# Expert tiles of 128 rows in place of 256, with the operands of the first product exchanged

### What is the reference?

```python
def _L0_ffn_ref(x, W1, b1, W2, b2, Wr, br):
    B, S, D, F, E = (4, 512, 256, 1024, 8)
    logits = x @ Wr + br
    idx = jnp.argmax(logits, axis=-1)
    probs = jax.nn.softmax(logits, axis=-1)
    gates = jnp.take_along_axis(probs, idx[..., None], axis=-1)[..., 0]
    ...
    for ei in range(e):
        h = jax.nn.gelu(xf @ W1[ei] + b1[ei], approximate=False)
        y = h @ W2[ei] + b2[ei]
        mask = (idxf == ei).astype(xf.dtype)
        out = out + y * (gf * mask)[:, None]
...
x = x + _L0_xattn_ref(_layernorm(x, axis=-1), ctx_1024, ctx_1024, ...)
x = x + _L0_ffn_ref(_layernorm(x, axis=-1), ...)
x = x + _L1_xattn_ref(_layernorm(x, axis=-1), ctx_1024, ctx_1024, ...)
x = x + _L1_ffn_ref(_layernorm(x, axis=-1), ...)
```

### What does the change do?

Tiles have 128 rows, 2048/128 + 7 = 23 of them, and are unrolled. The first product has the turned rows loaded and streams W1 in two halves of 512 columns, so its result has rows on the partitions. VectorE copies it out of PSUM, TensorE turns it in eight blocks of 128x128, and ScalarE's Gelu reads those. The second product is as before with one row block. TensorE's order is: turn the hidden of tile n, first product of n+1, turn the rows of n+2, second product of n. Each tile still loads its expert's W1, W2 and biases; rows, W1 and the rest are each loaded as soon as their own last reader is done.

```diff
-CT = 256
-TT = CT // P
+CT = P
 TILES = B * S // CT + E - 1
...
-            with sp.Fori(0, TURNS - 1) as i:
-                for r in range(RING):
-
-                    y_ready.wait(sp, i, r + 1)
-                    load_rows(i + 1, r)
-                    load_weights(i + 1, r)
+            for n in range(TILES - RING):
+
+                sp.wait_ge(turned, n + 1)
+                load_rows(n + RING)
+                sp.wait_ge(h_full, HALVES * (n + 1))
+                load_first(n + RING)
+                sp.wait_ge(y_ready, n + 1)
+                load_second(n + RING)
...
+            for n in range(TILES):
+                for c in range(FC):
+                    if c % (FC // HALVES) == 0:
+                        act.wait_ge(ht_full, HALVES * n + c // (FC // HALVES) + 1)
+                    if c == 0:
+                        act.wait_ge(w2_in[n % RING], 48 * (n // RING + 1))
+                    act.activation(hidden[:, n % 2, c, :], p_ht[:, c, :], ACT.Gelu, bias=b1[:, n % RING, c:c + 1])\
+                       .then_inc(h_ready, 1)
...
+            def copy_hidden(n):
+                for half in range(HALVES):
+                    dve.wait_ge(h_full, HALVES * n + half + 1)
+                    dve.tensor_copy(h_rows[:, n % 2, S * half:S * (half + 1)], p_h[:, HALVES * (n % 2) + half, :])\
+                       .then_inc(h_copied, 1)
+
+            def add_bias(n):
+                dve.wait_ge(h_used, n + 1)
+                if n:
+                    dve.wait_ge(y_stored, 16 * n)
+                dve.tensor_tensor(y[:, n % RING, :], p_y, b2[:, n % RING, :], ALU.add).then_inc(y_ready, 1)
...
-                            for k in range(DC):
-                                mm = pe.matmul(p_h[:, c % 4, 0:CT], w1[:, r, k, P * c:P * (c + 1)],
-                                               rows_t[:, r % 2, k, :], start=(k == 0), stop=(k == DC - 1))
...
-                            for t in range(TT):
-                                mm = pe.matmul(p_y[:, t, 0:D], hidden[:, d % 4, P * t:P * (t + 1)], w2[:, r, d, :],
-                                               start=(d == 0), stop=(d == FC - 1))
...
+            def first_product(n):
+                pe.wait_ge(w1_in[n % RING], 16 * (n // RING + 1))
+                pe.wait_ge(rows_t_ready, n + 1)
+                if n >= 2:
+                    pe.wait_ge(h_copied, HALVES * (n - 1))
+                for half in range(HALVES):
+                    for k in range(DC):
+                        mm = pe.matmul(p_h[:, HALVES * (n % 2) + half, :], rows_t[:, n % 2, k, :],
+                                       w1[:, n % RING, k, S * half:S * (half + 1)], start=(k == 0), stop=(k == DC - 1))
+                    mm.then_inc(h_full, 1)
+
+            def turn_hidden(n):
+                if n:
+                    pe.wait_ge(h_ready, FC * n)
+                for c in range(FC):
+                    if c % (FC // HALVES) == 0:
+                        pe.wait_ge(h_copied, HALVES * n + c // (FC // HALVES) + 1)
+                    mm = pe.transpose(p_ht[:, c, :], h_rows[:, n % 2, P * c:P * (c + 1)], ident[:])
+                    if (c + 1) % (FC // HALVES) == 0:
+                        mm.then_inc(ht_full, 1)
+
+            def second_product(n):
+                pe.wait_ge(w2_in[n % RING], 48 * (n // RING + 1))
+                if n:
+                    pe.wait_ge(y_ready, n)
+                for d in range(FC):
+                    pe.wait_ge(h_ready, FC * n + d + 1)
+                    mm = pe.matmul(p_y, hidden[:, n % 2, d, :], w2[:, n % RING, d, :],
+                                   start=(d == 0), stop=(d == FC - 1))
+                mm.then_inc(h_used, 1)
+
+            turn_rows_in(0)
+            turn_rows_in(1)
+            first_product(0)
+            for n in range(TILES):
+                turn_hidden(n)
+                if n + 1 < TILES:
+                    first_product(n + 1)
+                if n + 2 < TILES:
+                    turn_rows_in(n + 2)
+                second_product(n)
```

More of the change, by code:

```diff
@@ L40 @@
 FC = FF // P
-CT = 256
-TT = CT // P
+CT = P
 TILES = B * S // CT + E - 1
 RING = 3
-assert TILES % RING == 0
 class Count:
@@ L735, in mixture_attention1 @@
         STEPS_OF = B * S // CT
-        TURNS = TILES // RING
-        ZERO_PARTS = 5
+        HALVES = FF // S
+        ZERO_ROWS = 6 * P
+        ZERO_PARTS = -(-TILES * CT // ZERO_ROWS)
         HD = H1 * DK
@@ L766, in mixture_attention1 @@
         v_rows = v[:].rearrange("p g t d -> p (g t d)")
-        e_rows = v_rows[:, 0:RING * TT * D].rearrange("p (r t d) -> p r t d", r=RING, t=TT)
-        rows_t = o_raw[:].rearrange("p a (c n) -> p a c n", c=DC)
+        e_rows = v_rows[:, 0:RING * D].rearrange("p (r d) -> p r d", r=RING)
+        rows_t = o_raw[:, :, 0:DC * CT].rearrange("p a (c n) -> p a c n", c=DC)
         small = o_raw[:].rearrange("p a n -> p (a n)")
@@ L774, in mixture_attention1 @@
             small[:, P * i:P * (i + 1)].rearrange("p (t e) -> p t e", e=E) for i in range(1, 6))
-        tile_id, past = (small[:, P * i:P * i + TILES * E].rearrange("p (t e) -> p t e", e=E) for i in range(6, 8))
-        hidden = probs[:, NT].rearrange("p i (c n) -> p (i c) n", n=CT)
+        tile_id, past = (small[:, P * i:P * i + TILES * E].rearrange("p (t e) -> p t e", e=E) for i in (6, 3))
+        h_rows = o_norm[:, 0:4].rearrange("p (b a) n -> p b (a n)", b=2)
+        hidden = o_norm[:, 4:8].rearrange("p (b a) (c n) -> p b (a c) n", b=2, n=CT)
         small_2 = probs[:, NT].rearrange("p i n -> p (i n)")
@@ L782, in mixture_attention1 @@
                           for at in (5 * N_TILES * E, 5 * N_TILES * E + E * STEPS_OF))
-        yb = sb("yb", [P, RING * (TT + 1) * D])
-        y = yb[:, 0:RING * TT * D].rearrange("p (r t d) -> p r t d", r=RING, t=TT)
-        b2 = yb[:, RING * TT * D:RING * (TT + 1) * D].rearrange("p (r d) -> p r d", r=RING)
+        yb = sb("yb", [P, PAIRS * D])
+        y, b2 = (yb[:, RING * D * i:RING * D * (i + 1)].rearrange("p (r d) -> p r d", r=RING) for i in range(2))
         wo = yb[:, 0:PAIRS * D].rearrange("p (a d) -> p a d", d=D)
@@ L825, in mixture_attention1 @@
         p_h = p_s[:].rearrange("p a i n -> p (a i) n")
-        p_y = p_mo[:, M_BANKS - 1:M_BANKS + 1, :]
-        p_t = p_m[:, 0, :].rearrange("p (c n) -> p c n", c=DC)
+        p_y = p_mo[:, 3, 0:D]
+        p_t = p_mo[:, 0, 0:DC * CT].rearrange("p (c n) -> p c n", c=DC)
+        p_ht = p_mo[:, 1:3, :].rearrange("p a (c n) -> p (a c) n", n=CT)
         p_l = p_m[:, 1, 0:N_TILES * E].rearrange("p (t e) -> p t e", e=E)
-        p_rank, p_rank_sum = p_y[:, 0, 0:N_TILES * E], p_y[:, 1, 0:N_TILES * E]
+        p_rank, p_rank_sum = p_mo[:, 2, 0:N_TILES * E], p_mo[:, 3, 0:N_TILES * E]
         cleared, e_filled, e_consts, e_loaded = sem("cleared"), sem("e_filled"), sem("e_consts"), sem("e_loaded")
@@ L836, in mixture_attention1 @@
         slots_ready, owner_ready, scattered = sem("slots_ready"), sem("owner_ready"), sem("scattered")
[L837 to L845, removed]
+        rows_in, w1_in, w2_in = ([sem(f"{k}_in{r}") for r in range(RING)] for k in ("rows", "w1", "w2"))
+        turned, rows_t_ready = sem("turned"), sem("rows_t_ready")
+        h_full, h_copied, ht_full = sem("h_full"), sem("h_copied"), sem("ht_full")
+        h_ready, h_used, y_ready, y_stored = sem("h_ready"), sem("h_used"), sem("y_ready"), sem("y_stored")
         gathered = [sem(f"gathered{u}") for u in range(B)]
@@ L946, in _ @@
             sp.wait_ge(e_filled, 1)
[L947 to L954, removed]
+            for at in range(0, TILES * CT, ZERO_ROWS):
+                n = min(ZERO_ROWS, TILES * CT - at)
+                sp.dma_start(A["x_slots"][at:at + n, :].rearrange("(p r) d -> p (r d)", p=P),
+                             zeros[:, 0:n // P * D]).then_inc(cleared, 16)
@@ L955, in load_weights, with load_first, load_second @@
+            def load_first(n):
+                r = n % RING
+                e = sp.value_load(owner[0:1, n:n + 1], min_val=0, max_val=E - 1)
                 sp.dma_start(w1[:, r, :, :], A["L0_w1"][bass.ds(e, 1)].rearrange("o p c f -> p (o c) f"))\
-                  .then_inc(w_in[r].sem, 16)
+                  .then_inc(w1_in[r], 16)
+            def load_second(n):
+                r = n % RING
+                e = sp.value_load(owner[0:1, n:n + 1], min_val=0, max_val=E - 1)
                 sp.dma_start(b1[:, r, :], A["L0_b1"][bass.ds(e, 1)].rearrange("o p c -> p (o c)"))\
-                  .then_inc(w_in[r].sem, 16)
+                  .then_inc(w2_in[r], 16)
@@ L968, in _, with load_rows @@
+            def load_rows(n):
+                sp.dma_start(e_rows[:, n % RING, :], A["x_slots"][n * CT:(n + 1) * CT, :])\
+                  .then_inc(rows_in[n % RING], 16)
             sp.wait_ge(owner_ready, 1)
-            for r in range(RING):
-                load_weights(0, r)
+            for n in range(RING):
+                load_first(n)
+                load_second(n)
```

(59 more changed lines are left out.)

### What does the profiler show before the change?

One profiled execution on the slowest core, in us unless ns is written; L12 is line 12 of the kernel. 1 busy time (PEld: TensorE's weight loads), 2 busy tenths in 40 slices (PEclk: granted clock), 3 DMA queues, 4 the chain that ended last, 5 costly groups with the idle time before them and its releaser, 6 DMA issues. The chain is left out here.

```text
span 1637.9 us, 19061 instructions
## 1 busy us (share of the span) xinstructions
PE 1447.4 (88%) x6088; PEld 833.6 (51%) x6088; DVE 885.2 (54%) x1674; ACT 494.5 (30%) x618; POOL 450.9 (28%) x255
## 2 busy tenths in 40 slices
PE   5989899899536898986799999999999999997897
PEld 2335344343335777873344445444554446435786
DVE  5666676757520000003657664766466664686776
ACT  2443434435102222221133332333222332340221
POOL 2000000000231000004054453445344453472443
PEclk8999999999858999998799999999999999998999
DMA  6521223210346454525655552555525555520001
GB/s 164 146 39 20 41 30 52 39 27 14 114 165 196 152 185 159 177 80 123 111 82 80 81 84 42 78 91 78 78 39 90 77 83 71 78 87 20 1 1 52
DMA packets 63022, 136.15 MB, mean 83 GB/s; under 512 B 11600, under 2 KB 22224, under 8 KB 58352
## 3 DMA queue, kind: packets, MB, share of 16 engines
q1 hardware_dynamic: 60224, 127.26, 37.3%
q0 software_dynamic: 2736, 8.13, 1.5%
HBM read 58.55 MB, written 12.06 MB: 43 GB/s over the span
## 5 line engine op out<-in xcount | busy, mean ns | idle before, releaser
L1106 POOL TENSOR_TENSOR a_probs<-a_probs 128x1024 f32<-128x1024 f32 x128 | 304.9, 2382 | 387.8 <-PE a_p_mo L1734 387.3
L1182 ACT ACTIVATE a_probs<-a_p_s 128x1024 f32<-128x1024 f32 x160 | 164.0, 1025 | 341.8 <-PE a_p_s L1720 341.7
L424 DVE CUSTOM_DVE_ANT_0 a_scratch<-a_p_m,a_bias_q 128x512 bf16<-128x512 f32 x256 | 163.1, 687 | 76.8 <-PE a_p_m L579 76.7
L1398 DVE TENSOR_REDUCE a_max_ctx<-a_p_mo 128x1 f32<-128x512 f32 x256 | 161.6, 684 | 73.8 <-PE a_p_mo L1691 73.8
L334 ACT ACTIVATE a_probs<-a_p_s 128x1024 f32<-128x1024 f32 x128 | 130.6, 1025 | 139.7 <-PE a_p_s L604 139.2
L579 PE MATMUL a_p_m<-a_k_stack,a_q_stack 127*128 127x512 f32 x256 | 127.9, 542 | 14.1 <-DVE a_mx L424 7.0
L1734 PE MATMUL a_p_mo<-a_probs,a_v 128*64 128x512 f32 x512 | 139.0, 621 | 0.0
L1607 PE MATMUL a_p_s<-a_o_raw,a_w 128*128 128x256 f32 x480 | 123.3, 391 | 13.8 <-DVE a_o_raw L1327 13.8
L1719 PE MATMUL a_p_s<-a_q_hh,a_k_hl 128*128 128x512 f32 x256 | 128.9, 503 | 0.0
L1332 DVE TENSOR_TENSOR a_yb<-a_p_mo,a_yb 128x512 f32<-128x512 f32 x15 | 10.4, 692 | 218.4 <-PE a_p_mo L1616 218.4
L1616 PE MATMUL a_p_mo<-a_w,a_probs 128*128 128x256 f32 x480 | 118.7, 380 | 0.6 <-ACT a_probs L1158 0.6
(11 more groups left out here) (207 smaller groups left out, 2099.9 us busy)
## 6 DMA issues: line engine op xcount, KB each, us to landing
a_w<-in_L_w SPq DMA_DIRECT2D x30, 1024.0 KB, 7.8
a_q_hh<-a_hi SPq DMA_DIRECT2D x64, 256.0 KB, 5.0
a_k_hl<-a_hi SPq DMA_DIRECT2D x64, 128.0 KB, 6.6
a_k_hl<-a_lo SPq DMA_DIRECT2D x64, 128.0 KB, 6.9
a_k_h<-a_hi SPq DMA_DIRECT2D x32, 256.0 KB, 8.1
a_q_lm<-a_lo SPq DMA_DIRECT2D x32, 256.0 KB, 6.7
a_ctx_t<-in_ctx_t SPq DMA_DIRECT2D x8, 512.0 KB, 5.7
a_q_stack<-a_hi SPq DMA_DIRECT2D x32, 128.0 KB, 3.8
```

The costliest lines, as they stand in the source:

```text
L424: dve.tensor_tensor_reduce(scratch[:, fill.n % M_BANKS, :], m, bias_q[:, i % NT, :], 1.0, -3.0e38, ALU.add, ALU.max, mx[:, i:i + 1]).then_ ...
L1106: pool.tensor_tensor(probs[:, kt], probs[:, kt - 1], probs[:, kt], ALU.add)\
L1182: act.activation(probs[:, kt, :, :], p_s[:, (KT1 * p + kt) % 2, :, :], ACT.Exp).then_inc(exp_done.sem, 1)
L1398: dve.tensor_reduce(max_ctx[:, NT * head + t:NT * head + t + 1], m, AX, ALU.max)\
```

### How long did it take before?

| what | value |
|---|---|
| median of 3 runs | 1645.73 us (1643.57 to 1648.01) |
| profiled execution, its own time | 1639.63 us |
| its span | 1637.9 us |
| TensorE busy, of the span | 1447.4 us (88%) |
| VectorE busy | 885.2 us (54%) |
| ScalarE busy | 494.5 us (30%) |
| GpSimd busy | 450.9 us (28%) |
| bytes moved by the DMA queues | 136.15 MB, mean 83 GB/s |

### What was expected?

TensorE was taken to bound the experts: 23 tiles of 8.4 us (193 us) and about 3 us of filling and draining, 196 us in place of 242, end 46 us earlier, about 1600 us, range 1588 to 1618.

### What happened to the run time?

The kernel now needs 3.4% less time.

The kernel after the change took 1590.76 us in the median (1590.55 to 1591.42), the kernel before beside it 1646.76 us: a ratio of 0.9664, with a 95% interval of 0.9648 to 0.9679, 56 us less.

A forecast was written before the change was run, and what follows sets the result against it.

The forecast's parts named there:

- TensorE bounds the experts and keeps bounding them: Experts: TensorE, busy 44.26 of 49 us before, should just stay the limit, at 8.4 us a tile.
- 85% of the engines' time: Experts' transfers: some 2.5 MB a tile at 351 GB/s, 7.1 us per 8.4 us tile.
- VectorE and ScalarE some 3 us a tile: Experts' tiles after the change: VectorE and ScalarE have about 3 us of work each per tile.
- The way to a slower kernel: Experts' loads keep to 169 GB/s: a tile takes 14.8 us, kernel near 1745 us; chance of slower 0.05.
- The saving comes from padding: Experts: 2944 rows instead of 3840; the experts' end comes 46 us earlier.
- The added turning takes part of it back: Experts' tiles: ten turned blocks, about 1.5 us a tile, take back part of the padding's saving.
- the waits go: Experts' tiles: row copy two tiles ahead and no loop, so each tile's waits go, 0.94 us for the copy before.
- Ten turned (transposed) 128x128 blocks: TensorE in each experts' tile: ten turned blocks at about 0.15 us each, 1.5 us.
- Filling and draining the pipeline: Start and end of the experts' tiles: about 3 us beside 193 us for 23 tiles.
- Passes (single matmul instructions) of 512 columns at 0.43 us and of 256 at 0.216 us: Experts' two products: 8 passes of 512 columns and 16 of 256, 3.45 us each per tile.

### Why was the prediction right, and by how much it missed?

The forecast was 1600 us (1588 to 1618), faster; 1590.76 us was measured beside 1646.76 us before, inside the range and near its lower end. The main cause is the smaller number of padded rows: with as many rows as before, the changed kernel is no faster (1642.16 us beside 1644.2 us). Point by point:

- *TensorE bounds the experts and keeps bounding them.* It did: after the change it was busy 40.00 of 40 us at the full clock, with the DMA engines 0.89 busy at 315 GB/s. The forecast had given the transfers 85% of the engines' time, and VectorE and ScalarE some 3 us a tile; both took about 2.2 us (10.7 and 10.9 us in 40). The way to a slower kernel, loads that stay at the 169 GB/s of before, did not come: that rate had been what the old tiles asked for.
- *The saving comes from padding, 2944 rows in place of 3840.* With 30 tiles of 128 rows, 3840 rows again, the changed kernel took 1642.16 us beside 1644.2 us for the kernel before (0.9989, 0.9975 to 1.0003); the seven added tiles, which hold no input row, take 56.3 us of the experts' time, the whole gain.
- *The added turning takes part of it back, and the waits go.* Both happened, and they cancel. The old tiles of 256 rows, unrolled, without the drain at each turn of the loop and with their rows turned a tile ahead, gave a kernel of 1622.8 us beside 1644.2; its experts took 215.1 us in place of 241.4, 26.3 us less for waits and loop turns. Eight turned hidden blocks cost 0.87 us a tile, 26 us over 30 tiles, and the 30-tile kernel's experts took 242.3 us.
- *Ten turned (transposed) 128x128 blocks, two of the rows and eight of the hidden, at about 0.15 us each, 1.5 us a tile.* This is the step that missed. The 0.15 us was four blocks in 0.60 us, the length of a row in the timeline; that length holds the end of the last block, which overlaps what follows. From start to start eight blocks take 0.87 us and two 0.22 us: 1.09 us a tile, 0.41 us less than forecast, and 23 x 0.41 = 9.4 us is nearly the whole distance from 1600 to 1590.76. (Filling and draining the pipeline took 2.5 us, 186.0 less 23 tiles of 7.98 us, where 3 us were forecast.) The Trainium skill, "TensorE: Matmul & The Clock Gate", Part 4: PE-mode transpose, reports about 275 ns for a 128x128 block in one kernel, after 390 ns in isolation for a bf16 one. The trace has a median of 273 ns for a float32 block's record in the kernel after (272 before), near that, and yet the blocks follow each other every 0.11 us: the one is the length of an instruction, the other what it costs in a row of them.
- *Passes (single matmul instructions) of 512 columns at 0.43 us and of 256 at 0.216 us.* Eight of the first took 3.44 us, sixteen of the second 3.45 us, as forecast (3.45 and 3.45).

What the forecast did not ask is whether the exchange of operands was needed for the gain. It was not: with W1's 128x128 blocks loaded again and the 128 rows streamed, and without the copy and the eight turned hidden blocks, the kernel took 1571.27 us (ratio to before 0.9556, 0.9533 to 0.9579). A tile took 7.25 us in place of 7.98 us: the exchange made the first product 0.13 us shorter (3.44 us in place of 3.57) for 0.87 us of turned blocks. So the change's 56 us are the rows left out, with the waits' gain spent on turning the hidden blocks.

### What carries over to other kernels?

Where rows are grouped and each group is padded to whole tiles, count the padded rows first: with TensorE busy all the time, each tile of 128 rows left out here was worth 8.0 us, and a smaller tile paid because the transfers, which grow with the number of tiles, still fitted (0.89 of the engines' time). Compare stages before totals: what follows the experts, which no edit touched, took 892.6 us in one execution and 902.2 us in another. Cost an instruction in a row by the distance of the starts, not by its record or by the length of a merged row. Before an operand is exchanged to get longer streams, measure whether short streams cost more per column here; if they don't, the turning that the exchange needs is a loss.

### What was not expected of the hardware?

With W1's 128x128 blocks loaded and 128 rows streamed, weight loads of 128 columns, whose records last 0.19 us, followed each other with their passes of 128 columns every 0.112 us (32 in 3.57 us), so that short passes cost 0.87 ns per column where passes of 256 cost 0.84 (0.216 us). The Trainium skill, "TensorE: Matmul & The Clock Gate", section LDWEIGHTS (loading the stationary operand), puts a load at its columns divided by 1.2, in ns: an estimate of 107 ns for 128 columns. The spacing of 112 ns leaves room for that and not for the 190 ns of the record; what a load alone takes no run here shows. In the same run the DMA engines carried 335 to 349 GB/s at 0.95 of their time while TensorE stayed busy 39.66 to 40.00 of 40 us.
